# The last pair's own banks and buffers, a centred ternary weight, and attention on VectorE in two parts

### What does this kernel compute?

```python
x = L0_attn_a_x                                   # (8, 512, 128)
x = x + attn_a(_layernorm(x))                     # gated state recurrence, 8 heads
x = x + ffn(_layernorm(x))
x = x + attn_b(_layernorm(x))                     # 16 heads of 8, q k v with bias
x = x + ffn(_layernorm(x))

def attn_a(x):    # shortened
    u, B_proj, C_proj, scal = x @ in_proj_w.T, ...            # from sel_proj_w
    dt, lam, theta = softplus(scal[0] + dt_bias), sigmoid(scal[1]), scal[2]
    B_proj, C_proj = rope(B_proj, cumsum(dt * theta)), rope(C_proj, ...)
    # h = alpha*h + beta*Bx_prev + gamma*Bx ; y = h @ C_proj over all earlier positions
    return rmsnorm(y, rms_weight) @ out_proj_w.T

def ffn(x):       # the same weight both times
    delta = 0.7 * mean(abs(weight))
    w = where(weight > delta, 1, where(weight < -delta, -1, 0)) * alpha
    return x @ w.T + bias

def attn_b(x):    # dimension 0 (the 8 sequences) is the sequence of this attention
    q, k, v = split(x @ in_proj_w.T + in_proj_b)
    return softmax(q @ k.T / sqrt(8)) @ v @ out_proj_w.T + out_proj_b
```

### What was edited?

- Pair 3 gets banks 3, 4 and 5 and its own buffers for state, carried values, their square and their transpose, from `states` on; the waits for pair 2's use of the shared ones go.
- The two ffn norms are folded. The ternary weight is multiplied once by the centring matrix (`ffn_center`). The residual itself is transposed; the product is scaled by the root of the variance when it is added (`add_scaled`). `normal` is left only for the norm ahead of q, k, v.
- GpSimd loses its product and its weighting. Attention is split in two: queries of pairs 0 to 2, for which the keys of pair 3 are read from PSUM in one operation for three pairs (`late_keys`), and the queries of pair 3 (`late_query`). Each part has its own softmax (`soft`, `norm`). Pair 3's weighted values are halved on VectorE before TensorE sums them.
- Pair 3's q, k, v get their bias by small products ahead of the real ones, and ScalarE copies them out.
- Attention and what follows are stages of the list, staggered by pair; small products with zeros (`warm`) stand between them. The list's main part is reordered too.

```diff
-sum 3 6 1; values 3; ffn_turn 1; sum 3 7 0; turn_y 2; sum 3 7 1; sum_out 3 1; ffn 1; project 2; states 3; qkv_turn 1; ffn_in 2; carried 3; qkv 1;
-turn_y 3; ffn_turn 2; ffn 2; project 3; ffn_in 3; qkv_turn 2; ffn_turn 3; qkv 2; ffn 3; early 1; qkv_turn 3; early 0; early 2; qkv 3;
...
+sum 3 6 1; qkv_turn 0; band 3; scores 3; qkv 0; states 2; ffn_turn 1;
+sum 3 7 0; sum 3 7 1; carried 2; sum_out 3 1; ffn 1; states 3; values 3; qkv_turn 1; carried 3; turn_y 2; qkv 1; project 2; ffn_in 2; ffn_turn 2;
+turn_y 3; warm 0; ffn 2; project 3; ffn_turn 3; qkv_turn 2; ffn_in 3; ffn 3; qkv 2; qkv_turn 3; warm 1; early 1; warm 2; warm 3; warm 4; warm 5; qkv 3;
+early 0; warm 6; late_keys 0; warm 7; warm 8; warm 9; warm 10; warm 11; warm 12; early 2; warm 13; soft 0; warm 14; warm 15; warm 16; norm 0; warm 17;
+warm 18; weigh_values 0; warm 19; warm 20; warm 21; warm 22; warm 23; warm 24; warm 25; warm 26; warm 27; warm 28; warm 29; warm 30; weigh_values 1;
+warm 31; warm 32; late_query 0; att_sum 0; warm 33; warm 34; soft 1; weigh_values 2; att_sum 1; norm 1; residual 0; warm 35; weigh_values 3;
+residual 1; att_sum 2; last_turn 0; last 0; residual 2; last_turn 1; att_sum 3; last 1; warm 36; residual 3; last_turn 2; last_turn 3; last 2; warm 37;
+warm 38; last 3; warm 39;
...
+        yT = sb("yT", [P, 4, P])[:]
+        old = z_raw[:, 1].rearrange("p k e -> p (k e)")
+        state_last = old[:, 0:1024].rearrange("p (h c e) -> p h c e", h=H, c=2)
+        y_last, square_last = old[:, 1024:1536], old[:, 1536:2048]
+        yT_last = zs[:, 0:512].rearrange("p (j t) -> p j t", t=P)
...
+        def state_bank(o, r):
+
+            return (6 if o < PAIRS - 1 else 4) + r
...
+        def halved(eng, p):
+
+            one, other = prod[p][:, 0:PAIRS * D], prod[p][:, PAIRS * D:]
+            return eng.tensor_tensor(one, one, other, ALU.add)
...
             def ffn_in(p):
                 pool.wait_ge(ld_late, 128)
+                add_bias(0, p, x1_dve, b_f)
                 root(0, p)
-                add_bias(0, p, x1_dve, b_f)
...
+            def ffn_center(_):
+
+                act.wait_ge(fc_pe, 1)
+                evac(f_cent, bank(1)[:, P:2 * P]).then_inc(fc_act, 1)
...
+            def qkv(p):
+
+                if p < PAIRS - 1:
+                    return
+                act.wait_ge(q_pe, p + 1)
+                evac(qrow[:, p], bank(5)[:, 0:D]).then_inc(q_act, 1)
+                act.wait_ge(v_pe, 1)
+                evac(vals.rearrange("p (c j) e -> p j c e", c=2)[:, p], bank(4)[:, 0:2 * D].rearrange("p (c e) -> p c e", c=2)).then_inc(v_act, 1)
+                act.wait_ge(fresh_dve, 1)
+                evac(keys.rearrange("p (c j) e -> p j c e", c=2)[:, p], bank(3)[:, 0:2 * D].rearrange("p (c e) -> p c e", c=2)).then_inc(k_act, 1)
+
+            def preload_exp(_):
...
+            def add_scaled(n, p, pe_done, product, ready):
+
+                dve.wait_ge(pe_done, p + 1)
+                dve.wait_ge(biased[n], p + 1)
+                dve.wait_ge(ln_rstd[n], p + 1)
+                dve.scalar_tensor_tensor(xres[:, p], product, rs3[:, n, p:p + 1], xb[:, p], ALU.mult, ALU.add).then_inc(ready, 1)
...
-
             def ffn(p):
-                add_product(0, p, f_pe[0], bank(tail_bank(p))[:, D:2 * D], f_dve[0])
+                add_scaled(0, p, f_pe[0], bank(tail_bank(p))[:, D:2 * D], f_dve[0])
...
             def early(p):
-                score(p, 0, PAIRS - 1)
...
+            def late_keys(_):
+
+                dve.wait_ge(k_pe, 1)
+                fresh = bank(3)[:, 0:2 * D].rearrange("p (c e) -> p c e", c=2).unsqueeze(1).broadcast_to([P, PAIRS - 1, 2, D])
+                by = qrow[:, 0:PAIRS - 1].unsqueeze(2).broadcast_to([P, PAIRS - 1, 2, D])
+                product = prod[0][:, 0:2 * (PAIRS - 1) * D]
+                dve.tensor_tensor(product.rearrange("p (i c e) -> p i c e", c=2, e=D), fresh, by, ALU.mult).then_inc(fresh_dve, 1)
+                dve.wait_ge(fresh_dve, 1)
+                own(dve.tensor_reduce(att[:, 0:PAIRS - 1].rearrange("p i h (c j) -> p i c h j", c=2)[:, :, :, :, PAIRS - 1],
+                                      product.rearrange("p (i c h d) -> p i c h d", c=2, h=AH, d=AD), AX.X, ALU.add))
+
+            def late_query(_):
+
+                p = PAIRS - 1
+                dve.wait_ge(q_act, 1)
+                dve.wait_ge(k_act, 1)
+                by = qrow[:, p].unsqueeze(1).broadcast_to([P, NB, D])
+                own(dve.tensor_tensor(prod[p].rearrange("p (r e) -> p r e", e=D), by, keys, ALU.mult))
+                own(dve.tensor_reduce(att[:, p].rearrange("p h r -> p r h"), prod[p].rearrange("p (r h d) -> p r h d", h=AH, d=AD), AX.X, ALU.add))
...
+            def soft(k):
+
+                rows, top, total, shape = heads(k)
+                own(dve.tensor_reduce(top, rows, AX.X, ALU.max))
+                dve.tensor_tensor(rows, rows, top.unsqueeze(2).broadcast_to(shape), ALU.subtract).then_inc(soft_dve, 1)
...
+            def weigh_values(p):
+                dve.wait_ge(v_act, 1)
+                if p in (3,):
+                    own(weighted(dve, p))
+                    halved(dve, p).then_inc(pv_dve, 1)
+                else:
+                    weighted(dve, p).then_inc(pv_dve, 1)
+
+            def residual(p):
+                add_product(1, p, ob_pe, bank(p)[:, 2 * P:3 * P], x3_dve)
+                variance(2, p)
+
+            def last(p):
+                add_scaled(2, p, f_pe[1], bank(p)[:, 3 * P:], f_dve[1])
...
+            def ffn_center(_):
+
+                pe.wait_ge(fw_pool, 1)
+                pe.matmul(bank(1)[:, P:2 * P], centre[:], f_tern[:], start=True, stop=True).then_inc(fc_pe, 1)
+
+            def turned(n, p, src, ready, dst):
+                pe.wait_ge(ready, p + 1)
+                pe.transpose(dst, src[:, p], m("ident")).then_inc(ln_pe[n], 1)
 
             def ffn_product(n, p, dst):
-                pe.wait_ge(fw_pool, 1)
+                pe.wait_ge(fc_act, 1)
                 pe.wait_ge(ln_act[2 * n], p + 1)
-                pe.matmul(dst, xnT[:, p], f_tern[:], start=True, stop=True).then_inc(f_pe[n], 1)
+                pe.matmul(dst, xnT[:, p], f_cent, start=True, stop=True).then_inc(f_pe[n], 1)
...
+            def last_qkv():
+
+                p, one = PAIRS - 1, m("ones")[0:1, :]
+
+                both = [bank(b)[:, 0:2 * D].rearrange("p (c e) -> p c e", c=2) for b in (3, 4)]
+                for part in range(2):
+                    row = b_qkv[0:1, D * (1 + part):D * (2 + part)].unsqueeze(1).broadcast_to([1, 2, D])
+                    pe.matmul(both[part], one, row, start=True, stop=False, skip_group_check=True)
+                pe.matmul(bank(5)[:, 0:D], one, b_qkv[0:1, 0:D], start=True, stop=False, skip_group_check=True)
+                pe.wait_ge(ln_act[1], p + 1)
+                for c in range(2):
+                    last = pe.matmul(both[0][:, c], xn_twice[:, p, c], w_qkv[:, D:2 * D], start=False, stop=True, skip_group_check=True)
+                last.then_inc(k_pe, 1)
+                pe.matmul(bank(5)[:, 0:D], xnT[:, p], w_qkv[:, 0:D], start=False, stop=True, skip_group_check=True).then_inc(q_pe, 1)
+                for c in range(2):
+                    last = pe.matmul(both[1][:, c], xn_twice[:, p, c], w_qkv[:, 2 * D:], start=False, stop=True, skip_group_check=True)
+                last.then_inc(v_pe, 1)
 
             def qkv(p):
...
+            def att_sum(p):
+                parts = PAIRS if p in (3,) else NB
+                pe.wait_ge(pv_dve, p + 1)
+                for r in range(parts):
+                    last = pe.matmul(bank(p)[:, 0:P], prod[p][:, D * r:D * r + D], m("ident"), start=(r == 0), stop=(r == parts - 1))
+                last.then_inc(ao_pe, 1)
...
+            def warm(k):
+
+                if k == 0:
+                    pe.wait_ge(x1_dve, PAIRS - 1)
+                pe.matmul(bank(7)[:, 2 * P:3 * P], zeros[:, 0:P], zeros[:, 0:P], start=True, stop=True)
```

More of the change, by code:

```diff
@@ L64 @@
[L64 to L75, removed]
@@ new lines @@
+sum 0 6 1; u 2 5; values 0; weigh 0 7; weigh 1 1; u 2 6; u 2 7; weigh 1 2; dt_a 2;
+sum 0 7 0; sum 0 7 1; rope 1 0; sum 1 1 0; weigh 1 3; z 2 2; sum_out 0 1; z 2 3; turn 3 0; turn 3 1;
+sum 1 1 1; sum 1 2 0; dt_b 2; sum 1 2 1; u 3 0; weigh 1 4; preload 2; weigh 1 5;
+sum 1 3 0; sum 1 3 1; dt_c 2; alpha 2; beta 2; u 3 1; rope 1 1; turn_own 1 0; u 3 2; weigh 1 6; band 1; sum_out 1 0;
+sum 1 4 0; sums 2; turn_own 1 1; stats 3 1; u 3 3; scores 1; u 3 4; angles 2; z 3 0; z 3 1; cosines 2; states 0; weigh 1 7;
@@ new lines @@
+sum 1 5 0; u 3 5; rope 2 0; sum 1 5 1; sum 1 6 0; weights 2; carried 0; weigh 2 1; values 1; u 3 6;
+sum 1 6 1; weigh 2 2; u 3 7; turn_y 0; dt_a 3; sum 1 7 0; sum 1 7 1; project 0; rope 2 1; dt_b 3;
+sum 2 1 0; turn_own 2 0; preload 3; z 3 2; sum 2 1 1; z 3 3; dt_c 3; alpha 3; beta 3; turn_own 2 1; band 2;
+sum 2 2 0; scores 2; sum_out 1 1; sums 3; angles 3; sum 2 2 1; cosines 3; states 1; weigh 2 3; weigh 2 4; weigh 2 5; ffn_weights 0;
```

(62 more changed lines are left out.)

173 lines of the change are left out of this document (70 added, 103 removed).

### What does the profiler show before the change?

One profiled execution on the slowest core, in us unless ns is written; L12 is line 12 of the kernel. 1 busy time (PEld: TensorE's weight loads), 2 busy tenths in 40 slices (PEclk: granted clock), 3 DMA queues, 4 the chain that ended last, 5 costly groups with the idle time before them and its releaser, 6 DMA issues. The chain is left out here.

```text
span 216.9 us, 3850 instructions; the slowest of 8 cores (213.4 to 216.9 us)
## 1 busy us (share of the span) xinstructions
PE 189.8 (87%) x1424; PEld 140.9 (65%) x1424; DVE 161.8 (75%) x385; ACT 101.4 (47%) x208; POOL 43.2 (20%) x73
## 2 busy tenths in 40 slices
PE   7999899999999999999999999999998753219934
PEld 5778777867777678677766957467668541105923
DVE  3244798889996999978989869997432639989163
ACT  2307995699676895432885164233153212010110
POOL 0220150041000000060201106214014143405061
PEclk9988999999999999999999999999999965556995
DMA  6869940000000000000000000000000000000001
GB/s 129 213 170 227 189 36 2 3 0 0 0 3 0 5 0 3 0 0 3 0 0 5 2 0 3 0 3 0 3 0 2 3 0 0 2 0 0 0 0 48
DMA packets 4482, 5.70 MB, mean 26 GB/s; under 512 B 1008, under 2 KB 3440, under 8 KB 4336
## 3 DMA queue, kind: packets, MB, share of 16 engines
q1 hardware_dynamic: 4176, 4.99, 10.4%
q10 hardware_dynamic: 288, 0.47, 0.7%
HBM read 5.20 MB, written 0.26 MB: 25 GB/s over the span
## 5 line engine op out<-in xcount | busy, mean ns | idle before, releaser
L1041 PE MATMUL ps<-wu,x_all 128*128 128x512 f32 x96 | 46.9, 601 | 0.1
L316 DVE TENSOR_TENSOR wu<-u_buf,packed 128x1024 f32<-128x1024 f32 x28 | 33.6, 1222 | 0.7 <-PE ps L1037 0.6
L914 PE MATMUL ps<-w_hi,xT_hi 128*128 128x268 f32 (+2 forms) x80 | 31.2, 390 | 0.5 <-DVE w_lo L667 0.2
L448 ACT ACTIVATE z_raw<-ps 128x512 f32<-128x512 f32 (+2 forms) x32 | 13.6, 449 | 25.3 <-PE ps L1142 18.0
L915 PE MATMUL ps<-w_lo,xT_hi 128*128 128x268 f32 (+2 forms) x80 | 24.5, 306 | 0.0
L916 PE MATMUL ps<-w_hi,xT_lo 128*128 128x268 f32 (+2 forms) x80 | 24.5, 306 | 0.0
L448 ACT ACTIVATE u_buf<-ps 128x536 f32<-128x536 f32 (+1 forms) x32 | 19.2, 610 | 9.7 <-PE ps L916 8.5
L1041 PEld LDWEIGHTS ps<-wu,x_all 128*128 128x128 f32 x96 | 16.3, 190 | 10.6 <-issue 8.9
L392 POOL TENSOR_SCALAR rstd<-mv 128x4 f32<-128x4 f32 x8 | 3.2, 400 | 83.3 <-DVE mv L640 83.1
L914 PEld LDWEIGHTS ps<-w_hi,xT_hi 128*128 128x128 f32 x80 | 15.1, 189 | 6.8 <-issue 5.5
L915 PEld LDWEIGHTS ps<-w_lo,xT_hi 128*128 128x128 f32 x80 | 15.1, 189 | 3.3 <-issue 2.9
(11 more groups left out here) (175 smaller groups left out, 412.9 us busy)
## 6 DMA issues: line engine op xcount, KB each, us to landing
x_all<-x SPq DMA_DIRECT2D x4, 256.0 KB, 5.5
w_raw<-bc_w SPq DMA_DIRECT2D x1, 1024.0 KB, 10.6
mask<-mask_in SPq DMA_DIRECT2D x1, 768.0 KB, 12.2
x_all<-x SPq DMA_DIRECT2D x3, 192.0 KB, 5.0
w_raw<-us_w ACTq DMA_DIRECT2D x1, 268.0 KB, 5.2
x_all<-x SPq DMA_DIRECT2D x4, 64.0 KB, 3.7
w_out<-out_w SPq DMA_DIRECT2D x1, 256.0 KB, 5.8
out<-x_all SPq DMA_DIRECT2D x4, 64.0 KB, 1.6
```

The source lines that it names most:

```text
L316: return eng.tensor_tensor(wu[:, k % 3].rearrange("p (a c h e) -> p a c h e", a=2, c=2, e=PD), u, by, ALU.mult)
L448: return act.activation(dst, src, ACT.Copy)
L914: pe.matmul(dst, hi, w_hi[:, w], start=True, stop=False)
L1041: last = pe.matmul(bank(4 - 2 * c + part), x_all[:, tile_of(q, i), :], wu[:, slot, 512 * part:512 * part + 512], start=i == 1, stop=i == PRE)
```

### What were the times without the change?

| what | value |
|---|---|
| median of 3 executions | 217.37 us (217.19 to 218.38) |
| the profiled execution, its own time | 218.7 us |
| its span, slowest core | 216.9 us (cores 213.4 to 216.9) |
| TensorE (PE) busy | 189.8 us, 87% |
| VectorE (DVE) busy | 161.8 us, 75% |
| ScalarE (ACT) busy | 101.4 us, 47% |
| GpSimd (POOL) busy | 43.2 us, 20% |

### What was expected?

TensorE was taken to bound the kernel to about 165 us, then a chain of small steps over all engines, then VectorE. 217.4 - 1.5 - 1.5 - 7 = 207.4 us, range 203.5 to 211.5.

### What happened to the run time?

Run time went down by 3.8%.

| | before | changed kernel |
|---|---|---|
| median | 217.47 us (217.19 to 218.38, 4 executions) | 210.0 us (208.0 to 210.91, 4 executions) |
| ratio | | 0.9624, 95% interval 0.9566 to 0.9681 |
| span of the profiled execution, slowest core | 216.9 us | 206.2 us (cores 203.9 to 206.2) |

The kernel became 3.8% faster by the ratio; the medians differ by 7.5 us. The profiled execution of the changed kernel took 208.0 us and was the fastest of the four, and that of the kernel before took 218.7 us, more than any of its four. So the two traces lie further apart than the medians do.

A forecast was written before the change was run, and what follows sets the result against it.

The forecast's parts named there:

- the main term: From the last weighting to the last ffn sum: 13.2 us become 6, a gain of 7 us.
- The end: After the last weighting: staggered by pair, roots beside the products, 13.2 us become 6, a gain of 7.
- The attention: From 180.06 to 201.61 us: VectorE does all four pairs undisturbed by GpSimd, in about 20 us; gain 1.5 us.
- Ahead of the attention: Last pair's residual to attention start: folded norm and own banks move the start from 180.06 to 178.5, gaining 1.5 us.
- The way to the other side: VectorE waits for late products, halves cost 4 us, reordered main part loses 5 us of TensorE time: 219 us; slower 0.04.
- The small products: TensorE's small warming products with zeros: they do little for the forecast time.
- the start of the sum: The whole kernel's time before, 217.4 us, from which gains read from the profile's timeline were subtracted.

### Why was the prediction right, and where it missed?

The forecast was 207.4 us (203.5 to 211.5), faster; measured were 210.0 us. The direction and the main term came out. Of 10 us forecast, 7.5 were measured.

**The main cause.** The kernel is faster because its last part, in which TensorE sums the weighted values over the sequences and each pair then passes residual, norm and ffn, lost its waits: from the last weighting to the last ffn sum it shrank from 13.25 to 5.04 us. That is 8.2 of the 9.7 us that the cores gained from their first `u` product (the start of the main stage) on. Attention and end together went from 34.80 to 26.56 us, and two runs divide these 8.24 us:

- With the end in layers again (each of its steps for all four pairs before the next step) and the attention unsplit, they took 31.37 us. So folding, the move of GpSimd's share to VectorE and the smaller edits beside them (the halved last sum, pair 3's bias and copies off VectorE) give 3.4 us, 1.6 in the attention and 1.8 in the end.
- With the attention split and the end in layers they took 28.72 us: the split gives 2.65 us. It makes the end 3.5 us shorter and the attention 0.9 us longer.
- The staggered end gives the last 2.2 us.

The first step isn't divided further. For folding there are two measures. From the first residual to the last sum passed 8.44 us before and 6.2 us in both layered kernels with the folded norm, 2.2 us less. With the last norm unfolded in the split, layered kernel, attention and end took 32.02 us, 3.3 us more; but that stretch then took 9.37 us, more than before the change, so the 3.3 us hold more than the folding.

**The end (forecast: 13.2 us become 6, by staggering and by roots beside the products).** It measured 5.04 us plus 0.83 us of residual work set in front, 5.9 us. That the size was right is partly luck, as the mechanism was incomplete: the split attention, which the forecast counted only as a matter of VectorE's load, brings more of it (3.5 us) than the staggering (2.9 us). Before, VectorE stood still for 4.8 us behind its last weighting while TensorE summed; with the attention unsplit again it stood still for 5.2 us, with the split 1.7 us. Part of that is the clock, as TensorE's first sum took 3.21 us behind an idle time of 4.07 us, and 1.95 us at the full clock. Nor are the parts independent. With both ffn norms unfolded and the end still staggered the kernel took 224.65 us, more than before the change, and attention and end 34.9 us; with only the last norm unfolded and the end in layers they took 32.0 us. An argued, not isolated, reading: staggering needs a chain without waits in it, and the folding makes one. The roots are not quite beside the products either: the last sum still waits 0.56 us for GpSimd's root.

**The attention (forecast: 21.5 us become 20, as GpSimd no longer disturbs VectorE).** With the attention unsplit and the end in layers it took 19.92 us, so this term holds for VectorE's taking over pair 3. What the forecast put at nothing is the split: with it the attention took 20.80 us, of which 0.59 us is a wait for ScalarE's exponential, and with pair 0's residual inside 21.52 us. The forecast also read the disturbance wrongly, as 1.81 us for each of three weightings. Two took 1.2 us, and the one that began while GpSimd's own weighting was running took 3.15 us. The sum is the same: 1.76 us come back from the weightings and 1.69 us from a 256-element product that took 2.11 us where its neighbours took 0.42. That is 3.45 us back. GpSimd's product (1.22 us), its weighting (1.21) and the halving (0.69) are 3.12 us of new work. VectorE also no longer adds pair 3's bias (0.42, 0.41 and 0.28 us), and its softmax in two parts takes 4.06 us of operations instead of 3.31. The Trainium skill, GPSIMD Engine Reference, section Specifications, says that GpSimd's access to SBUF is shared with VectorE, with contention for VectorE instructions that have two SBUF inputs; the weightings have two, and 3.15 against 1.22 us agrees.

**Ahead of the attention (forecast: it starts 1.5 us earlier, through own banks and the folded norm).** From the first `u` product it starts 1.46 us earlier (162.56 us before, 161.10 after). The number came out, the reason was half wrong. Pair 3's residual does not come earlier but 0.7 us later (+1.82 us behind the sums, -1.16 us in the main stage). Pair 3's states do start about 1 us earlier, but pair 2's carried values and transposes and pair 3's values now stand behind the last sum and ahead of that residual. No run gives the banks back alone, so what they are worth is open. All the gain comes behind the residual, 6.31 to 4.19 us. Of it, 0.9 us lies between the start of pair 2's q, k, v products and the attention (on the slowest cores 176.47 to 180.06 us before, 174.83 to 177.50 after): four of them take 1.13 us at the full clock instead of 1.93 us at half.

**The way to the other side (forecast: VectorE waits in its order, the halves cost 4 us, the reordered list 5 us of TensorE time; 219 us).** It didn't come: the split cost VectorE 0.9 us, and in the 50 us from 100 us on TensorE stood idle 2.5 us instead of 0.5. In the staggered order with the norms unfolded VectorE did wait so, and the kernel took 224.65 us.

**The small products (forecast: they do little).** Without all forty the kernel took 209.22 us, not slower. The granted clock did fall, to 0.50 from 185 to 195 us, but where VectorE sets the time. (The forecast took the whole last 50 us of the kernel before to be at half clock; there it was 0.50 from 175 to 195 us and 1.00 again from 200 to 210 us.) The Trainium skill, TensorE: Matmul & The Clock Gate, section Loop structure matters more than you think, says that a long wait for a DMA between products lets the engine go cold. Here the wait is for VectorE, TensorE ran nothing from 185 to 190 us, and the clock fell the same way; the time shows that it costs nothing while another engine is the limit.

**What is missing (forecast 207.4, measured 210.0 us).** The step that missed is the start of the sum: 217.4 us less what one core of one execution gains. The core read was the slowest of an execution of 218.7 us, with its first `u` product at 17.65 us where the cores' median was 14.97. Two things are seen in the numbers. First, the forecast put nothing ahead of the first `u` product. In the profiled executions the median core reaches it at 14.97 us before and 16.06 us after, and at 15.2 to 16.2 us in the seven other variants. So of the 9.7 us about 8.6 are left (the median core's span fell by 8.9 us, from 214.5 to 205.6). With one such execution of the kernel before, it isn't shown that the change itself does this. Second, the slowest of eight cores sets the time. In the changed kernel that core took 206.2 us in the profiled execution and 208.2, 208.2 and 209.1 us in the three others, in which one to four cores had a mean clock of 0.967 to 0.976; its cores at 0.992 took about 204 us. Not every late core had the lower clock: one took 208.2 us at 0.984. Where the clock falls was traced in variants of the kernel only. Behind a 2.02 us wait of TensorE in the main stage it was 0.66 for 5 us on two cores, and the stage took 145.2 instead of 143.0 us. With that wait removed, the stage took 142.2 us on all cores, and the kernel still 209.53 us, with a core at 0.50 from 175 to 185 us instead. More small products ahead of the sums kept the clock at 1.00 there and gave 210.37 us. What makes a core lose its clock in one place or another stays open.

### What carries over to other kernels?

When an engine takes work over from another, look at when the engine behind it gets its first input, not only at the sum of its own work: the split attention cost VectorE 0.9 us and still gave 2.65 us. Fold a norm into the weights before staggering a chain: folding took 2.2 us out of the layered end, and the staggered order with the norms unfolded was slower than the kernel before. Don't add up what single edits cost when taken back: they depend on what else stands. Read several cores, and several executions' slowest, before you subtract from the median; one core's start alone lay 2.7 us from the median core's here.

### What did the runs show of the hardware?

- The clock can fall behind a short wait. In the kernel without the small products TensorE idled for 2.02 us in the main stage, the same on every core. Two cores then had 0.66 from 145 to 150 us, and eight products took 2.79 us instead of 1.99; a third took 2.56 us. The other five took 1.99 us.
- A VectorE operation that reads two tensors from SBUF can wait for a GpSimd operation nearly to its end. A weighting of 1,024 elements that began at 197.33 us, while a GpSimd weighting ran from 196.23 to 199.40 us, took 3.15 us. The one that began 0.04 us before GpSimd's took 1.22 us, as they do alone.
- The other way round, small GpSimd operations on one column stretch. Beside pair 3's weighting (197.09 to 198.30 us) the scaling of the variance took 1.08 us and not 0.19, and the root that began at 198.43 us, beside the halving, 1.00 us and not 0.55. Timeline of the changed kernel, core 2:

```profile
197.26 1.08 POOL L459 TENSOR_SCALAR rs<-mv 128x1 f32<-128x1 f32 x1
...
198.43 1.00 POOL L460 TENSOR_TENSOR rs<-rs,mhalf 128x1 f32<-128x1 f32 x1
...
202.90 0.19 POOL L459 TENSOR_SCALAR rs<-mv 128x1 f32<-128x1 f32 x1
...
203.18 0.55 POOL L460 TENSOR_TENSOR rs<-rs,mhalf 128x1 f32<-128x1 f32 x1
```
